# An alignment and mixture-of-experts kernel: other orders in the first stage, the residual x in the accumulation, a paired router pass, index before hidden product

### What does this kernel compute?

```python
def align_one(small, large):                 # large: layernorm(x)[b], 100 rows; small: ctx[b], 361 rows
    D = pairwise_euclidean(small, large)
    R[i, j] = D[i, j] + min(R[i-1, j], R[i, j-1], R[i-1, j-1])
    path = backtrack(R)                      # ties: diagonal, up, left
    return zeros.at[path_j].add(small[path_i])
x = x + align_one(ctx, layernorm(x))
y = layernorm(x)
h = y + layernorm(y, ln1) @ attn_w.T
t = layernorm(h, ln2)
weights, experts = softmax(top_2(t @ gate_w.T))
out = sum over the 2 experts of weight * (silu(t @ gate.T) * (t @ up.T)) @ down.T
return x + h + out
```

### Which lines change?

- The second load of x goes out on the same queue as the others; the order of squares, distances, sums of squares and turns in the first stage is another one, and 15 warming products instead of 17 open the kernel.
- The path stage has no step for i = 0; the first entry of `exit_n` is worked out from a constant `corner`.
- The two parts of the spans go to separate banks, and their signals are given for each chunk of 128 context rows instead of each group.
- x is multiplied by the identity into the banks of the expanded rows (`start_expanded`) during the path stage, the expansion accumulates onto it, and ScalarE copies the sum out (`copy_expanded`) where VectorE added x. Warming products are fewer and spread over other waits.
- The router's last norm and logits run for two groups at once; the order of the pipeline is another one.
- A Silu of one column stands after the sigmoid; tile 2's weights are issued after the gathered inputs of tile 1 are turned; `hidden(0, 0)` stands after the slot index and the parts of the weights.

```diff
@@ -40,11 +40,11 @@
...
-DEC_LAST = [(1, 3), (0, 1)]
+DEC_LAST = (1, 3)
 BIG = 1e30
...
-IDLE = 17
+IDLE = 15
...
@@ -364,6 +365,7 @@
         def _(sp):
             load_x(sp, 0)
             load_ctx(sp, 0)
+            load_x(sp, 1)
             load_x(sp, 2)
...
@@ -499,10 +501,10 @@
 
             add_shift(0)
             add_shift(1)
+            add_h(0)
+            add_h(1)
             add_shift(2)
-            add_h(0)
             add_shift(3)
-            add_h(1)
             add_h(2)
             add_h(3)
 
...
@@ -549,8 +551,6 @@
         def _(act):
             act.wait_ge(s_pool, 2)
             nc.scalar.activation(std[:, 1, 0:1], eps[:, 0:1], ACT.Sqrt)
-            act.wait_ge(s_pool, POOL_FIRST)
-            load_x(act, 1)
 
             def first_deviation(g):
                 act.wait_ge(s_var, g + 1)
...
@@ -585,12 +585,12 @@
             first_deviation(2)
             first_deviation(3)
             squares(1)
+            squares(2)
             copy_turned_x(2)
+            squares(3)
             distances(0, 2)
-            squares(2)
             copy_turned_x(3)
             distances(2, 2)
-            squares(3)
             distances(4, 2)
             distances(6, 1)
             distances(7, 1)
...
@@ -671,16 +671,21 @@
                         count_diags(n, i0, i1)
 
             act.wait_ge(s_sums, 1)
-            nc.scalar.activation(spans_at[0:NB, :, :], bank[7][0:NB, 0:2 * J].rearrange("p (q j) -> p q j", q=2),
+            nc.scalar.activation(spans_at[0:NB, :, :], bank[0][0:NB, 0:2 * J].rearrange("p (q j) -> p q j", q=2),
                                  ACT.Copy).then_inc(s_at, 1)
             act.wait_ge(s_pool, POOL_ALL)
             for g in range(PG):
-                act.wait_ge(s_wide, g + 1)
+                act.wait_ge(s_wide, g // 2 + 1)
                 for c in range(CN):
-                    last = nc.scalar.activation(off_centre[0:CROWS[c], g, c, :].rearrange("p (b j) -> p b j", b=2),
-                                                bank[g][0:CROWS[c], 0:4 * J].rearrange("p (b q j) -> p b q j", b=2, q=2)[:, :, 0, :],
-                                                ACT.Abs, bias=row_bias[0:CROWS[c], c:c + 1])
-                last.then_inc(s_abs, 1)
+                    nc.scalar.activation(off_centre[0:CROWS[c], g, c, :].rearrange("p (b j) -> p b j", b=2),
+                                         bank[g // 2][0:CROWS[c], g % 2 * 2 * J:(g % 2 + 1) * 2 * J].rearrange("p (b j) -> p b j", b=2),
+                                         ACT.Abs, bias=row_bias[0:CROWS[c], c:c + 1]).then_inc(s_abs, 1)
+
+            def copy_expanded(g):
+                act.wait_ge(s_exp, g + 1)
+                nc.scalar.activation(xs[0:J, 2 * g:2 * g + 2, :], bank[4 + g][0:J, :].rearrange("p (b h) -> p b h", b=2),
+                                     ACT.Copy).then_inc(s_x2, 1)
+
             def deviation(g):
                 act.wait_ge(s_mv, g + 1)
                 nc.scalar.activation(std[0:J, 0, 2 * g:2 * g + 2], mv[0:J, 0, 2 * g:2 * g + 2, 1],
...
@@ -696,46 +701,49 @@
 
             def second_norm(g):
                 act.wait_ge(s_scale, g + 1)
+                act.wait_ge(s_x2, g + 1)
                 for b in (2 * g, 2 * g + 1):
                     last = nc.scalar.activation(xn[0:J, b, :], xs[0:J, b, :], ACT.Identity,
                                                 scale=rstd[0:J, 0, b:b + 1], bias=shift[0:J, 0, b:b + 1])
                 last.then_inc(s_y, 1)
 
             def h_deviation(g):
-                act.wait_ge(s_hv, g + 1)
-                nc.scalar.activation(std[0:J, 2, 2 * g:2 * g + 2], mv[0:J, 2, 2 * g:2 * g + 2, 1],
-                                     ACT.Sqrt, bias=eps[0:J, 0:1]).then_inc(s_hdev, 1)
+                act.wait_ge(s_hv, g + 2)
+                nc.scalar.activation(std[0:J, 2, 2 * g:2 * g + 4], mv[0:J, 2, 2 * g:2 * g + 4, 1], ACT.Sqrt,
+                                     bias=eps[0:J, 0:1]).then_inc(s_hdev, 1)
 
             def third_norm(g):
-                act.wait_ge(s_hscale, g + 1)
+                act.wait_ge(s_hscale, g // 2 + 1)
                 for b in (2 * g, 2 * g + 1):
                     last = nc.scalar.activation(zs[0:J, b, :], xn[0:J, b, :], ACT.Identity,
                                                 scale=rstd[0:J, 2, b:b + 1], bias=shift[0:J, 2, b:b + 1])
                 last.then_inc(s_t, 1)
 
+            copy_expanded(0)
+            copy_turned(0)
             deviation(0)
-            copy_turned(0)
+            copy_expanded(1)
+            second_norm(0)
             deviation(1)
-            second_norm(0)
+            copy_turned(1)
             second_norm(1)
+            copy_expanded(2)
             deviation(2)
-            copy_turned(1)
+            copy_turned(2)
+            h_deviation(0)
+            copy_expanded(3)
             second_norm(2)
-            h_deviation(0)
             deviation(3)
-            copy_turned(2)
             copy_turned(3)
             second_norm(3)
-            h_deviation(1)
-            act.wait_ge(s_exp, PG)
             third_norm(0)
             third_norm(1)
             h_deviation(2)
             third_norm(2)
-            h_deviation(3)
             third_norm(3)
             act.wait_ge(s_dif, 1)
             nc.scalar.activation(tops[0:J, :, :], tops[0:J, :, :], ACT.Sigmoid).then_inc(s_sig, 1)
+            nc.scalar.activation(std[:, 1, 0:1], eps[:, 0:1], ACT.Silu)
 
             def silu(n, q):
                 act.wait_ge(s_gate, n + 1)
@@ -763,6 +771,7 @@
             load_tile(1, 1)
             silu(0, 0)
             silu(1, 1)
+            act.wait_ge(s_in_t, 2)
             load_tile(2, 0)
             with act.Fori(0, (NT - 2) // 2) as i:
                 tile(2 * i + 1, 1)
...
@@ -842,13 +851,13 @@
             square_out(0)
             add_halves(1)
             square_out(1)
+            add_halves(2)
             square_out(2)
             square_out(3)
-            add_halves(2)
             norms_by_row(4)
+            add_halves(3)
             square_out(4)
             square_out(5)
-            add_halves(3)
             square_out(6)
             square_out(7)
 
...
@@ -866,6 +875,7 @@
             nc.vector.tensor_scalar(forward[:, :], way8, -1.0 / KB, 1.0, ALU.mult, ALU.add)
             nc.vector.tensor_scalar(sign[:, :], way8, -2.0 / KB, 1.0, ALU.mult, ALU.add)
             nc.vector.tensor_scalar(centre[:, :], way8, (4.0 * NP + 4.0) / KB / KB, -4.0 / KB, ALU.mult, ALU.add)
+            nc.vector.tensor_scalar(corner[:, :], way8, 2.0 * PAD / KB, 2.0, ALU.mult, ALU.add)
...
@@ -956,7 +966,7 @@
 
             halo(W)
             enter(W, joins_left[:, :].bitcast(U16))
-            for i in reversed(range(W)):
+            for i in reversed(range(1, W)):
                 dve.wait_ge(s_enter, 2 * (W - i))
                 nc.vector.tensor_tensor_scan(reach[:, i, 1:BR + 2], stops[:, i, :], reach[:, i + 1, 0:BR + 1],
                                              below[:, i:i + 1], ALU.max, ALU.min).then_inc(s_back, 1)
@@ -965,35 +975,32 @@
                         step(find_passed(i0, i1))
                     if i == i0 - 2:
                         find_diags(i0, i1).then_inc(s_diag, 1)
-                if i == 0:
-                    step(find_passed(*DEC_LAST[0]))
                 dve.wait_ge(s_back, W - i)
-                if i:
+                if i > 1:
                     halo(i)
                 enter(i, left_bits[:, i, :])
             dve.wait_ge(s_v, done[0])
-            step(find_diags(*DEC_LAST[0]))
-            dve.wait_ge(s_enter, 2 * W + 1)
-            link(find_passed(*DEC_LAST[1]))
-            link(find_diags(*DEC_LAST[1]))
-            count_late(0, 3)
+            dve.wait_ge(s_enter, 2 * W - 1)
+            link(find_passed(*DEC_LAST))
+            link(find_diags(*DEC_LAST))
+            count_late(*DEC_LAST)
             dve.wait_ge(s_v, done[0])
             dve.wait_ge(s_reach, W - 2)
             dve.wait_ge(s_diags, W - 3)
-            link(nc.vector.tensor_tensor(exit_n[:, :], reach_n[:, 0:W], diag_n[:, :], ALU.add))
+            nc.vector.tensor_tensor(exit_n[:, 0:1], corner[:, :], reach_n[:, 1:2], ALU.subtract)
+            link(nc.vector.tensor_tensor(exit_n[:, 1:W], reach_n[:, 1:W], diag_n[:, 1:W], ALU.add))
             link(nc.vector.scalar_tensor_tensor(first_n[:, :], reach_n[:, 1:W + 1], 3.0, exit_n[:, :], ALU.mult, ALU.add))
             nc.vector.tensor_tensor(spans[:, 1, :], reach_n[:, 1:W + 1], exit_n[:, :], ALU.subtract)
             nc.vector.tensor_scalar(spans[:, 0, :], first_n[:, :], sign[:, :], centre[:, :], ALU.mult,
                                     ALU.add).then_inc(s_spans, 1)
 
             for g in range(PG):
-                dve.wait_ge(s_abs, g + 1)
                 for c in range(CN):
-                    size = bank[g][0:CROWS[c], 0:4 * J].rearrange("p (b q j) -> p b q j", b=2, q=2)[:, :, 1, :]
```

(93 more changed lines are left out.)

### Where does the old version spend its time?

How to read it: one execution, slowest core, us unless ns; L and a number is a source line. 1 busy time by engine, 2 the same in 40 slices (tenths; PEclk the granted TensorE clock), 3 DMA queues, 4 the chain that set the end, 5 groups by cost and what they waited for, 6 DMA issues and landing times. The chain is left out here.

```text
span 348.8 us, 6596 instructions
## 1 busy us (share of the span) xinstructions
PE 280.4 (80%) x1932; PEld 247.9 (71%) x1933; DVE 170.2 (49%) x852; ACT 99.5 (29%) x383; POOL 60.1 (17%) x79
## 2 busy tenths in 40 slices
PE   7983668870003999889489999999999999999992
PEld 2762557870002777458379999999999999999991
DVE  3944788879999688887512222122221222211220
ACT  2483134335778546532001010110101101101010
POOL 1720000000000005410212221122211222201111
PEclk9998599896555999999879999999999999999998
DMA  7922989930000000027925699979778666786311
GB/s 186 248 68 69 136 309 333 425 148 0 2 0 3 1 0 2 1 85 224 340 69 161 177 313 302 331 208 297 219 255 263 175 196 199 254 249 181 102 15 17
DMA packets 36239, 57.26 MB, mean 164 GB/s; under 512 B 10021, under 2 KB 17541, under 8 KB 34833
## 3 DMA queue, kind: packets, MB, share of 16 engines
q10 hardware_dynamic: 19818, 32.33, 27.7%
q1 hardware_dynamic: 13376, 20.62, 18.6%
q0 software_dynamic: 3024, 4.07, 7.5%
HBM read 52.09 MB, written 4.91 MB: 163 GB/s over the span
## 5 line engine op out<-in xcount | busy, mean ns | idle before, releaser
L1509 PE MATMUL bank<-big,weights 128*128 128x128 f32 x1024 | 121.2, 277 | 1.5 <-DVE big L1107 1.5
L1509 PEld LDWEIGHTS bank<-big,weights 128*128 128x128 f32 x1024 | 119.4, 194 | 3.1 <-issue 1.4
L1116 DVE TENSOR_TENSOR big<-cost,bank 128x512 f32<-128x512 f32 x32 | 22.0, 687 | 111.1 <-PE bank L1509 67.8
L744 ACT ACTIVATE cost<-bank 128x512 f32<-128x512 f32 x32 | 19.1, 597 | 153.8 <-PE bank L1509 153.8
L1521 PE MATMUL bank<-weights,big 128*128 x256 | 61.0, 381 | 0.3 <-issue 0.2
L1521 PEld LDWEIGHTS bank<-weights,big 128*128 128x128 f32 x256 | 46.1, 190 | 5.9 <-issue 0.9
L1308 PE MATMUL bank<-attn_w,ident 128*128 128x256 f32 x38 | 11.1, 452 | 33.7 <-DVE reach L961 33.7
L513 POOL DMA_INDIRECT cost<-normed_rows,fetch x15 | 14.9, 993 | 118.2 <-PE bank L1496 100.7
L1308 PEld LDWEIGHTS bank<-attn_w,ident 128*128 128x128 f32 x38 | 8.5, 231 | 35.5 <-issue 34.0
L531 POOL DMA_INDIRECT out<-big,target x16 | 25.3, 1583 | 36.5 <-DVE big L1123 32.8
L492 POOL TENSOR_TENSOR xn<-xn,shift_row 100x512 f32<-100x512 f32 x4 | 5.0, 1269 | 116.2 <-ACT xn L700 116.2
(11 more groups left out here) (260 smaller groups left out, 384.1 us busy)
## 6 DMA issues: line engine op xcount, KB each, us to landing
weights<-gate_proj ACTq DMA_DIRECT2D x30, 512.0 KB, 6.0
weights<-up_proj ACTq DMA_DIRECT2D x30, 512.0 KB, 7.0
weights<-down_proj SPq DMA_DIRECT2D x8, 1024.0 KB, 16.0
shared<-ctx_t SPq DMA_DIRECT2D x8, 300.0 KB, 6.5
ctxn<-ctx_n SPq DMA_DIRECT2D x2, 1024.0 KB, 6.1
weights<-gate_proj SPq DMA_DIRECT2D x2, 512.0 KB, 12.0
weights<-up_proj SPq DMA_DIRECT2D x2, 512.0 KB, 13.1
distance_rows<-turned SPq DMA_DIRECT2D x6, 143.8 KB
```

Source lines behind the costliest of these rows:

```text
L744: nc.scalar.activation(act_g[:, q, :], bank[q][:, :], ACT.Silu).then_inc(s_silu, 1)
L1116: nc.vector.tensor_tensor(hidT[:, q, :, :], act_g[:, q, :].rearrange("p (f j) -> p f j", f=4), bank[2 + q][:, :].rearrange("p (f j) -> p f ...
L1509: last = nc.tensor.matmul(bank[2 * k + q][:, f * ST:(f + 1) * ST], gate_up_w[:, p, k, c, o:o + 128], tT[:, p, c, :], start=(c == 0), stop= ...
```

### How fast was the old version?

| what | value |
|---|---|
| median of 3 executions | 351.78 us (350.61 to 353.94) |
| the profiled execution's own time | 350.58 us |
| its span in the profile | 348.8 us |
| TensorE busy | 280.4 us (80%) |
| VectorE busy | 170.2 us (49%) |
| ScalarE busy | 99.5 us (29%) |
| first step of the cost stage (VectorE, L899) | 36.03 us |
| spans ready (VectorE, L986), started | 118.56 us |
| products of the first tile (TensorE, L1509), started | 159.19 us |
| products of the second tile, started | 176.48 us |

### Faster or slower?

Faster: a run takes 3.0% less time than it did.

The changed kernel takes 341.26 us, the median of 4 executions (339.94 to 342.26), against 351.19 us for the kernel before (4 executions): a ratio of 0.970, 95% interval 0.963 to 0.978. The profiled execution took 340.55 us, with a span of 338.8 us.

A forecast was written before the change was run, and what follows sets the result against it. The kernel was taken as a chain of stages, each paying for its own last wait, with the closing loop bound by TensorE. 1.7 + 0.7 + 2.2 + 2.3 + 1 + 1 = 8.9 us off 351.78 gives 342.9 us, range 339.5 to 348.

The forecast's parts named there:

- First stage: Start of the kernel: TensorE's 1.77 us wait for a late sum of squares goes, stores and reload follow: 1.7 us less.
- Path stage: Path stage: one of 57 steps is dropped, some 0.7 us less.
- Middle: Broadcast to router's last index: expansion starts about 1 us earlier, two paired logits passes replace four; together about 2.2 us.
- TensorE had almost no gap: First expansion to last attention product: TensorE was nearly never idle and its work stays; no saving claimed inside this stretch.
- pairing the router's passes: After the last attention product (8.3 us to last index): two logits passes instead of four shorten the tail; within 2.2 us.
- Start of the experts: Before the second tile: TensorE idle 4.99 us for the gather; index first saves 2.3 us, later weights 1 us.
- the earlier slot index: Start of the experts: slot index ahead of the hidden product releases the gather sooner, 2.3 us less.
- issuing the third tile's weights later: Start of the experts: these weights no longer share the DMA engines with the gather, 1 us less by estimate.
- Clock: Second tile's first 32 products (5.17 us against 3.74 later): a shorter gap leaves the clock higher, 1 us back.
- The other side: Expansion and attention: fewer warming products, low clock, 20 us of products up to twice as long, 354 us; slower: 0.03.

### Why the prediction came out right, and where it did not

The forecast was 342.9 us, and the measured time is 341.26 us. The main cause of the outcome is the idle time in front of the second tile of the experts: that stretch fell from 17.29 to 13.23 us, 4.06 of the 10.0 us of the span, and with the edits there taken back it took 17.24 us again and the kernel 347.08 us. The rest came from the first stage (2.27 us), the middle (2.48 us), the cost stage (1.31 us) and the path (0.54 us), less 0.66 us behind the second tile's start.

- **First stage, forecast 1.7 us for a wait of TensorE on a late sum of squares: right.** The wait of 1.77 us (in front of the seventh of the eight pairs of norm products, which the forecast calls the sixth) is gone, and the cost stage starts 2.27 us earlier. The stage also starts its first distance product 0.8 us earlier and has a new wait of 0.55 us. With the old orders alone put back the wait was 1.75 us, and the kernel took 345.35 us. In that profile the clock fell behind the wait and another 1.3 us went, which the forecast did not price.
- **Path stage, forecast 0.7 us for one step of 57: right**, measured 0.54 us.
- **Middle (expansion, attention, router), forecast 2.2 us: the size right, its parts wrong.** The forecast had said that from the first expansion to the last attention product TensorE had almost no gap and that its work stays. That step failed: this stretch grew by 1.12 us, and TensorE now waits 1.74 us there for ScalarE's copy. It had also said that pairing the router's passes shortens the tail behind the last attention product. That tail shrank by 3.03 us, but with one group at a time it still took 5.42 us against 5.23, so it was the order of the pipeline that shortened it. What pairing saves in this order is a longer wait ahead of the tail: without it the kernel took 344.49 us. With x added on VectorE it took 343.68 us. A further 0.54 us was given back, mostly because warming products laid out for the longer tail now stand in front of the product that ranks the tokens.
- **Start of the experts, forecast 2.3 us for the earlier slot index, which releases the gather of the second tile's rows, and 1 us for issuing the third tile's weights later: the wait right, the sum wrong.** The step that failed is that each has a term of its own. The weights' later issue taken back alone left the stretch at 13.24 us, the early index taken back alone (with the table load) left it at 13.25 us, and both together made it 17.24 us. The gather landed 0.1 to 1.1 us behind the load of weights issued last ahead of it in all eight profiles. That load belonged to the third tile only where the index was late and the weights early; either edit alone keeps the third tile's loads behind the gather. No run moved the loads by themselves, so this order is read from the landings. Below 13.2 us the stretch does not go in any of the runs; VectorE's slot weights and a gap of 0.97 us then hold it.
- **Clock, forecast 1 us back at the second tile from a shorter gap: wrong.** The wait before that tile is down from 4.99 us in front of the turned rows to 2.25 us in front of the products, and the clock fell all the same: the 32 products took 5.46 us against 5.17 us. The step had taken a shorter wait for enough, and the length of the wait does not tell here. A wait of 2.41 us in front of the same products was followed by a fall in one kernel (5.46 us) and by none in another (3.83 us), and one of 1.68 us by a fall.
- **Cost stage, not in the forecast: 1.31 us.** In the kernel before the clock fell between 66.6 and 70 us, and in the changed kernel's profile it did not. It fell with the changed first stage too, in the kernel with the hidden product first, so this piece is not shown to be the change's doing.
- **The other side, low clock through expansion and attention from fewer warming products: did not happen.** In the changed kernel the granted clock was 1.00 from 110 us to the second tile. TensorE had not less to do ahead of the spans but more: four products of x (6.31 us) and eight warming products (4.03 us), where fourteen warming products took 8.38 us. In three other profiles, with the same products ahead of it, the expansion began at 1.2 GHz and the stretch took 1.5 to 1.6 us more, since the clock was at 2.4 GHz again some 3 us later. The forecast 354 us is 11 us above the other forecast and would have needed over half of those 20 us of products at the low clock.

So the sum of 8.9 us came close to the measured 9.9 us partly by luck: the clock at the second tile, missed by 1.3 us, and the cost stage, not foreseen with 1.3 us, cancel. What is left over is a start of the experts better by 0.8 us and a first stage better by 0.6 us. The middle's 2.2 us is luck too in its parts: a loss of 1.12 us that was not foreseen stands against a tail that shrank by more than was forecast.

The Trainium skill, in "TensorE: Matmul & The Clock Gate", section "What's actually happening", says that the chip watches TensorE's activity by a clock of its own that does not start with the kernel, so that the place where the clock changes varies. The traces fit that, but no run shows it to be the cause: one and the same cost stage took 42.05 us in five profiles and 43.36 us in three.

### What carries over to other kernels?

Two remedies for one wait are not to be added: ask what the stretch is held by once the first is in, and what the second still finds (here each of two edits won the whole 4.0 us). For a transfer, look at what was issued ahead of it, not only at when it starts: a gather that started 2.15 us later landed 0.55 us later, and one that started just as late but behind 1 MB of further loads landed another 4.5 us later (times from the first tile's first product). A wait of TensorE in a chain of dependent products can be charged twice, for itself and for slower products behind it: here 1.75 us of wait drew 1.3 us more, and 1.55 us drew 1.51 us more, but waits of 1.77 and 2.41 us in other profiles drew nothing. After a stage has been made shorter, the warming products laid out for its old length are to be counted again. And two profiles are to be compared stage by stage for falls of the clock before a difference is put down to the change.

### What did the runs show of the hardware that was not expected?

- The rows of a gather (128 of 1 KB) landed 3.0, 4.6, 5.9 and 7.5 us after its start, in step with the 512 KB load issued last ahead of it: 0.1 to 1.1 us behind that load's landing in all eight profiles. Loads that began 1.0 us behind its start did not show: it took 5.2 us beside them, within the 4.3 to 5.9 us of four kernels without them.
- The granted clock fell behind waits of 1.75 us (first stage, old orders), 1.68 and 2.25 us (second tile), and in other profiles did not fall behind waits of 1.77 us (first stage), 1.78 and 2.41 us (second tile). Another wait of 2.41 us at the second tile did have a fall behind it. The length of a wait alone did not tell.
- Loading another table for ScalarE took 1.28 us, and the Silu behind it began at once: 163.34 us for the load and 164.64 us for the Silu in the kernel before.
